# CIN tower with an MLP: order of layer 0's groups, of its loads and of the low weights

### What is the reference?

```python
def _L0_rec_ref(inputs, w0, w1, w2, b0, b1, b2):        # inputs: 256 x 39 x 16
    x0 = xk = inputs
    direct = []
    for idx, (W, b) in enumerate([(w0, b0), (w1, b1), (w2, b2)]):
        z = jnp.einsum('bhd,bkd,hks->bsd', x0, xk, W) + b[None, :, None]
        z = jax.nn.relu(z)                                # 128 maps
        if idx != 2:
            half = z.shape[1] // 2
            xk = z[:, :half, :]
            direct.append(z[:, half:, :])
        else:
            direct.append(z)
    return jnp.sum(jnp.concatenate(direct, axis=1), axis=-1)

e = jnp.stack([tbl_0[ids[:, 0]], ..., tbl_38[ids[:, 38]]], axis=1)   # 512 rows of the batch
z = _L0_rec_ref(e, ...)
h = jnp.concatenate([z, dense_ctx], axis=1)
h = jnp.maximum(h @ W_top1 + b_top1, 0.0)
h = jnp.maximum(h @ W_top2 + b_top2, 0.0)
y = h @ W_top3
```

### Which lines change?

The list of groups has all of layer 0 behind layer 1's last pair. In the first half of a body the second write of the transposed x0, the wait for it, and the loads of `x0a` and the first four `x0b` tiles are issued ahead of the x0rep loads of layer 2's last group; in the second half those x0 loads are issued ahead of all x0rep loads, once layer 0's last product has been made. In the prologue VectorE makes the low weights after layer 0's last product instead of its third, the stacked ones first and the others in falling order of their place, and ScalarE waits only for the first of them.

```diff
--- before.py
+++ after.py
@@ -148,7 +148,7 @@

         one, zero = layer(1, b), layer(0, b + 1)
         assert len(zero) == AHEAD
-        return one[:-1] + zero[:1] + one[-1:] + zero[1:]
+        return one + zero

     def n_tiles(groups, what):
         return sum(what(g.layer, t) for g in groups for t in g.tiles)
@@ -556,29 +556,32 @@
             heads(1)
             rest_of_x0b(1, run, 1)

-            def one_half(run, i, turned):
+            def one_half(run, i, turned, written):

                 b = run.b0 + i
-                for at, (n, g) in enumerate(zip(run.find(2, i), GROUPS[2])):
+                if written:
+                    sp.wait_ge(s_prod, run.products(run.find(0, i + 1)[-1]))
+                    heads(b + 2)
+                groups = list(zip(run.find(2, i), GROUPS[2]))
+                for at, (n, g) in enumerate(groups):
+                    if at + 1 == len(groups) and turned is not None:
+                        write_stage(turned, 1)
+                        sp.wait_ge(s_dram, turned * 128 + 32)
+                        heads(b + 2)
                     sp.wait_ge(s_prod, run.products(n))
                     for t in g:
                         load_x0rep(b + 1, t)
                     if turned is not None and at == STAGE_AT:
                         write_stage(turned, 0)
-                if turned is not None:
-                    write_stage(turned, 1)
-                    sp.wait_ge(s_dram, turned * 128 + 32)

             with nc.Fori(0, BT - 1, engines=[mybir.EngineType.SP], hint_back_edge=True) as bt:
                 run = Run(body, bt)
-                one_half(run, 0, bt + 1)
-                heads(bt * 2 + 2)
+                one_half(run, 0, bt + 1, False)
                 rest_of_x0b(bt * 2 + 2, run, 2)
-                one_half(run, 1, None)
-                heads(bt * 2 + 3)
+                one_half(run, 1, None, True)
                 rest_of_x0b(bt * 2 + 3, run, 3)
             run = Run(tail, BT - 1)
-            one_half(run, 0, None)
+            one_half(run, 0, None, False)


             sp.wait_ge(s_prod, run.products(-1))
@@ -830,7 +833,8 @@
                         c0 = part * MAIN
                         act.activation(y_sb[:, c0:c0 + n], bank[0:1, 0:n], ACT.Copy).then_inc(s_mlp_act, 1)

-            act.wait_ge(s_wlow, N_LOW)
+
+            act.wait_ge(s_wlow, max(len(cut_at) - N_CUT, 0))
             groups(Run(prologue), {})
             with nc.Fori(0, BT - 1, engines=[mybir.EngineType.Activation], hint_back_edge=True) as bt:
                 groups(Run(body, bt), TURN_AT)
@@ -919,13 +923,13 @@
             def low_weights():

                 dve.wait_ge(s_whigh, N_HIGH)
-                for l, t in tiles_of("split"):
+                for l, t in tiles_of("stack"):
+                    dve.tensor_tensor(w_stack_low[:, w_at[l, t], :], raw(l, t, MAPS),
+                                      w_stack[0:MAPS, w_at[l, t], :].bitcast(F32), ALU.subtract).then_inc(s_wlow, 1)
+                for l, t in sorted(tiles_of("split"), key=cut_at.get, reverse=True):
                     r = ROWS[l][t]
                     dve.tensor_tensor(w_low[0:r, w_at[l, t], :], raw(l, t, r),
                                       w_high[0:r, w_at[l, t], :].bitcast(F32), ALU.subtract).then_inc(s_wlow, 1)
-                for l, t in tiles_of("stack"):
-                    dve.tensor_tensor(w_stack_low[:, w_at[l, t], :], raw(l, t, MAPS),
-                                      w_stack[0:MAPS, w_at[l, t], :].bitcast(F32), ALU.subtract).then_inc(s_wlow, 1)

             def sum01(b):
                 dve.wait_ge(s_read[1], (b + 1) * CH)
@@ -1013,7 +1017,7 @@
                         in1 = z[l - 1]
                     in1 = in1.unsqueeze(1).broadcast_to((rows, size, COLS))
                     dve.tensor_tensor(dst, in0, in1, ALU.mult).then_inc(s_prod, 1)
-                    if run.prologue and n == 2:
+                    if run.prologue and n == len(GROUPS[0]):
                         low_weights()
                     for m in range(lows_made, n - LOW_LAG + 1):
                         low_part(run, m)
```

### Where does the old version spend its time?

One profiled execution on the slowest core, in us unless ns is written; L12 is line 12 of the kernel. 1 busy time (PEld: TensorE's weight loads), 2 busy tenths in 40 slices (PEclk: granted clock), 3 DMA queues, 4 the chain that ended last, 5 costly groups with the idle time before them and its releaser, 6 DMA issues.

```text
span 697.4 us, 7619 instructions
## 1 busy us (share of the span) xinstructions
PE 664.3 (95%) x2047; PEld 372.7 (53%) x2047; DVE 566.4 (81%) x339; ACT 242.9 (35%) x314; POOL 403.1 (58%) x239
## 2 busy tenths in 40 slices
PE   6677999999999999999999999999999999999996
PEld 5533544655455555655455555555555546554554
DVE  7664949987899989987898889997899969984560
ACT  1223323441352425241453227240634145323421
POOL 6573986568589784578559974443444415450440
PEclk9777999999999999999999999999999999999998
DMA  7699965995399937986499739985599539940000
GB/s 205 168 243 230 233 211 123 236 253 162 107 233 234 239 91 182 236 209 175 124 230 233 195 86 218 243 205 177 138 239 242 170 82 234 239 114 0 0 1 2
DMA packets 51018, 121.02 MB, mean 174 GB/s; under 512 B 11391, under 2 KB 23001, under 8 KB 50886
## 3 DMA queue, kind: packets, MB, share of 16 engines
q1 hardware_dynamic: 43463, 115.88, 67.0%
q0 software_dynamic: 4320, 1.11, 1.7%
q10 hardware_dynamic: 3212, 3.77, 1.7%
HBM read 118.17 MB, written 4.91 MB: 177 GB/s over the span
## 4 chain that ended last, share of the span: by engine, by line
PE 69%; DVE 8%; DMA 8%; issue 5%; SPq 5%; POOL 2%; ACTq 1%; ACT 1%; DVEq 0%; POOLq 0%
PE banks L1115 65%; DVE prod L1015 5%; DMA x0b<-x_dram 4%; SPq L520 3%; DMA w_rows<-in_L_rec_w_dram 2%; POOL low L624 2%; DVE low L968 1%; DVE low L964 1%; PE banks L1221 1%; DMA x_dram<-turned 1%; ACTq L466 1%; POOL emb L611 1%; PE banks L1215 1%; PE banks L1214 1%; SPq L491 1%
## 5 line engine op out<-in xcount | busy, mean ns | idle before, releaser
L1115 PE MATMUL banks<-prod,w_whole 128*128 128x512 f32 (+1 forms) x928 | 429.3, 599 | 12.4 <-DVE prod L1015 12.4
L1015 DVE TENSOR_TENSOR prod<-x0rep,banks 128x2048 f32<-128x2048 f32 (+1 forms) x161 | 357.4, 2267 | 29.9 <-PE banks L1115 10.7
L624 POOL TENSOR_TENSOR low<-prod,high 128x1024 fp32r<-128x1024 f32 x96 | 239.5, 2497 | 216.6 <-ACT high L795 144.6
L1115 PEld LDWEIGHTS banks<-prod,w_whole 128*128 128x128 f32 (+1 forms) x928 | 176.2, 192 | 180.1 <-issue 157.7
L795 ACT ACTIVATE high<-prod 128x1024 fp32r<-128x1024 f32 x128 | 134.7, 1057 | 233.8 <-DVE prod L1015 196.9
L611 POOL DMA_INDIRECT emb<-in_tbl_dram,ids_sb x135 | 162.8, 1206 | 54.4 <-issue 38.5
L1115 PE MATMUL banks<-high,w_high 128*128 128x512 f32 x256 | 128.9, 584 | 0.0
L1015 DVE TENSOR_TENSOR prod<-x0b,x0a 117x2048 f32<-117x2048 f32 (+1 forms) x28 | 67.8, 2427 | 33.0 <-DMA x0b<-x_dram 32.0
L1115 PE MATMUL banks<-low,w_high 128*128 128x512 f32 x256 | 89.0, 429 | 3.2 <-POOL low L624 2.0
L1115 PE MATMUL banks<-high,w_low 128*128 128x512 f32 x256 | 80.6, 396 | 0.0
L1115 PEld LDWEIGHTS banks<-high,w_high 128*128 128x128 f32 x256 | 48.9, 191 | 58.7 <-issue 55.6
(11 more groups left out here) (79 smaller groups left out, 182.5 us busy)
## 6 DMA issues: line engine op xcount, KB each, us to landing
x0rep<-x_dram SPq DMA_DIRECT2D x312, 256.0 KB, 10.6
x0b<-x_dram SPq DMA_DIRECT2D x49, 468.0 KB
x0a<-x_dram SPq DMA_DIRECT2D x7, 468.0 KB
emb<-in_tbl_dram,ids_sb POOLq DMA_INDIRECT x135
x_dram<-turned SPq DMA_DIRECT2D x24, 78.0 KB
w_cols<-in_L_rec_w_dram ACTq DMA_DIRECT2D x1, 760.5 KB
w_rows<-in_L_rec_w_dram ACTq DMA_DIRECT2D x1, 760.5 KB
w_whole<-in_L_rec_w_dram SPq DMA_DIRECT2D x1, 576.0 KB
```

What stands on the lines that cost most here:

```text
L624: pool.tensor_tensor(low[:, g.low_slot[k], :], prod[:, g.slot + k, :], high[:, g.high_slot[k], :].bitcast(F32), ALU.subtract).then_inc(s_l ...
L1015: dve.tensor_tensor(dst, in0, in1, ALU.mult).then_inc(s_prod, 1)
L1115: mm = pe.matmul(z[l][:, cols], weights, data[:, cols], start=start, stop=stop)
```

### How long did it take before?

| | |
|---|---|
| median of 3 runs | 700.14 us (697.03 to 702.07) |
| profiled execution: time, span | 699.18 us, 697.4 us |
| TensorE matmul busy | 664.3 us (95%) |
| VectorE busy | 566.4 us (81%) |
| GpSimd, ScalarE busy | 403.1 us (58%), 242.9 us (35%) |
| mean granted TensorE clock | 0.98 |
| DMA | 121.02 MB, mean 174 GB/s |

### What was expected?

The prediction took TensorE to bound the steady part, with VectorE's x0b waits mostly hidden. From 700.14 us it summed minus 3, minus 2, plus 3 to 4 to 698 us, range 688 to 708.

### Did it help?

The kernel now needs 1.2% more time.

The changed kernel takes 708.14 us (706.67 to 709.29, five runs) against 700.14 us before (five runs): a ratio of 1.0117, 95% interval 1.0085 to 1.0149. It is slower by a little over 1%. The profiled execution took 707.43 us, with a span of 705.6 us, 8.2 us longer than before.

The account below looks back on a forecast made before the run.

Parts of the forecast that it names:

- VectorE's loss: In the three halves staging the next batch tile: VectorE was to lose some 3 us in each.
- this last term: In the forecast's sum: plus 3 to 4 us, written without a name, after minus 3 and minus 2.
- VectorE's 24.0 us of x0b waits: Between 130 and 640 us: mostly hidden behind products made ahead; TensorE idles only 2.3 us, so it can win a few microseconds.
- The wait for x0rep: Last layer-1 pair, staging half: loads land near 324 us, VectorE arrives at 317.6 us; about 6 us instead of 4.43.
- 9.3 and about 5 us: Staging half: 9.3 us from issue to the product at 321.99 us, about 5 us for what lies behind.
- The pause on TensorE: In each of three staging halves: TensorE was to save its 1.1 us gap, minus 3 in the sum.
- The third product of layer 0: In the staging half: loses one pair of cover (2.3 us), so its wait grows from 1.6 to about 3.5 us.
- The prologue: At the kernel's start: low weights leave layer 0's path; a later x0b wait of 5.44 us stays; 1 to 2 us counted.
- The other halves: Halves that do not stage the next batch tile: said to wait little before the change.
- The strongest way to the other side: Held-back x0rep starves TensorE in every staging half, shorter cover costs 1 us elsewhere: 709 us; slower by over 1%, chance 0.20.

### Why was the prediction wrong?

**What was predicted.** No clear difference: 698 us, within 688 to 708. In the half of each body that stages the next batch tile VectorE was to lose some 3 us, 9 us in the three bodies. The sum took 3 us off because TensorE was to save a pause of 1.1 us in each of these halves, took 2 us off for the prologue, and added 3 to 4 us. The forecast does not say what this last term is; the only loss that it names for it is VectorE's. Measured: 708.14 us, ratio 1.0117.

**The main cause.** In the half of each body that stages the next batch tile, the last four x0rep loads now stand in the queue behind the four x0b tiles, while the pair of layer 1 that needs them comes ahead of every product of layer 0. VectorE stood idle there for 8.2, 10.1 and 5.5 us in the three bodies. With these loads alone put back ahead of the x0 write the kernel took 694.07 us, ratio 0.9943; with them only moved ahead of the four x0b tiles, 693.19 us, ratio 0.9912; and on the kernel before this queue order alone took 705.1 us, ratio 1.0096.

**The step that failed: how much of VectorE's loss reaches the end.** The forecast took TensorE for the bound, on the ground that VectorE's 24.0 us of x0b waits cost TensorE only 2.3 us. So it let only 3 to 4 of VectorE's 9 us through, and set the saved pauses against them. From the start of layer 1's fourth pair to that of layer 2's first product, in the staging half, VectorE took

| body | before | changed | changed, x0rep loads put back |
|---|---|---|---|
| 1 | 39.9 us | 43.6 us | 39.7 us |
| 2 | 40.0 us | 45.1 us | 35.6 us |
| 3 | 38.5 us | 40.5 us | 35.8 us |

that is 3.7, 5.1 and 2.0 us more than before, 10.8 us where 9 were forecast. The changed kernel was 1.6 us ahead at the first of these starts and ended 8.2 us behind, so it lost 9.8 us in between: nearly all of VectorE's loss, and not 3 to 4 of 9 us. That 10.8 us lie near 9 is in part luck. Against the kernel with the x0rep loads put back the changed one took 18.1 us more in these stretches, where the forecast's 6 us of x0rep wait in place of 4.43 us of x0b wait gives 4.7 us for the three; and the rest of the change took 7.3 us off them, where the forecast had counted a loss.

Why the loss reached the end can be read from the chain of waits that ended last, but was not tried apart. In the second body of the kernel before it already ran through VectorE's sums and products and GpSimd's low parts from 336 to 369 us, just where layer 2 begins behind the staging half (start, us, what):

```profile
336.43 0.69 ACT direct L742
...
337.97 1.69 DVE sums L933
339.79 2.29 DVE prod L1015
342.25 1.07 ACT high L795
343.45 2.37 POOL low L624
...
367.12 2.40 POOL low L624
369.56 60.27 PE banks L1115 x172
```

In the changed kernel layer 2 began at 347.32 instead of 339.79 us, 7.5 us later, and TensorE's long run behind the low parts followed 7.1 us later:

```profile
376.62 60.27 PE banks L1119 x172
```

In the first and the third body of the kernel before, the chain passes to VectorE some 13 us after layer 2's start. That VectorE's waits are hidden at their present length does not say that more can be added.

**The wait for x0rep was sized too small.** About 6 us were forecast; 8.2, 10.1 and 5.5 us came. x0a went out nearly as soon as estimated (the write's wait fell from 11.1 to 6.9 us, by 4.2 us where 3 to 4 were forecast). The five x0 loads and the four x0rep loads then took 18.9 us from x0a's issue to the product that needed the last of them (311.17 to 330.08 us), where 15.5 had been allowed (308.5 to 324 us). The terms given for this, 9.3 and about 5 us, add up to 14.3 us, and the first of them, from x0a's issue at 312.33 us to the product at 321.99 us, is 9.7 us by the rows. The Trainium skill, in "DMA: Bandwidth & Descriptors", section "Queues, rings and completion order", says that each DMA engine consumes one queue's descriptors in ring order; the traces agree, as the same four loads landed 10.5 us after their issue behind five x0 loads and 5.5 us behind one.

**The pause on TensorE did not go away.** 1.1 us a half were to be saved, 3 us in all. The kernel before had such a pause in the first two bodies only, 2.3 us together. In the changed kernel TensorE waited 0.5 us for layer 1's last pair and 1.4 us for layer 0's third product in the first body, and in the second the pause grew from 1.13 to 2.43 us, for the pair that had waited for x0rep:

```profile
328.79 3.70 PE L1115 MATMUL banks<-prod,w_whole 117*128 117x512 f32 x8 [1.13 <-DVE prod L1015]
```

```profile
332.50 0.73 PE L1119 MATMUL banks<-low,w_high 128*128 128x512 f32 x2 [2.43 <-DVE prod L1019]
```

Half a microsecond after TensorE came back its clock fell to half. The windows of the changed kernel around it (us; busy us and instructions of TensorE, its weight loads, VectorE, ScalarE and GpSimd; granted clock; DMA share; GB/s):

```profile
331.00:332.00 1.00, 0.00 (x0) 0.00 (x0) 1.00 (x1) 0.00 (x0) 0.70 (x2) 1.00 0.09 8
332.00:333.00 1.00, 0.50 (x2) 0.47 (x3) 1.00 (x2) 0.00 (x0) 0.82 (x1) 1.00 0.07 8
333.00:334.00 1.00, 1.00 (x3) 0.44 (x3) 1.00 (x1) 0.00 (x0) 0.87 (x1) 0.57 0.11 8
334.00:335.00 1.00, 1.00 (x3) 0.48 (x2) 1.00 (x2) 0.00 (x0) 1.00 (x1) 0.50 0.00 0
335.00:336.00 1.00, 1.00 (x2) 0.38 (x2) 1.00 (x1) 0.00 (x0) 0.39 (x1) 0.50 0.00 0
```

**The third product of layer 0** was forecast to wait 3.5 us for lack of cover (the products that VectorE makes while the x0b tiles asked for after the first product are on their way) and waited 4.7, 4.3 and 4.3 us. That was the mechanism, but not a cost of the order of groups as such: with the new order alone on the kernel before, the time was 695.05 us, ratio 0.9941. The forecast counted this order as a loss of cover and missed its gain: layer 0's first product needs x0b one pair later (x0b waits 24.0 to 12.4 us), and four groups instead of three stand between layer 1's end and layer 2's start, which hides the evacuation that VectorE's sums waited for in the loop. That these two are the whole gain of 0.6% was read from the traces and not tried apart.

**The prologue** was to give 1 to 2 us, against a later x0b transfer that does not move. Layer 1's first product did start at 55.99 instead of 62.07 us, 6.1 us sooner, and the layer-0 product that waits for x0b at 102.36 instead of 104.65 us. But with the order of groups changed alone, and the low weights as before, that product stood at 102.75 us; and 0.9 us of the lead was there at layer 0's very first product (33.55 against 34.44 us), ahead of everything that was changed. So no gain of the low weights is shown. The new order with and without the low weights and the second half's early loads came to 0.9943 and 0.9941.

**The other halves** were said to wait little. In the second half of the first body the changed kernel waited 0.96 and 2.44 us for x0rep and 4.0 us at layer 0's third product, and took 39.5 us from layer 1's fourth pair to the next layer 2, against 38.0 us before; in the second and third bodies VectorE waited only 1.2 us for x0b in that half. With the x0rep loads put back that half of the first body had no x0rep wait, and its x0b waits were 0.5 us each.

The strongest way to the other side that was named, 709 us with the held-back x0rep starving TensorE in every staging half, came nearest; it had been given a chance of 0.20. The late x0rep is what happened in all three halves. But TensorE itself waited for that pair only in the first two, 0.5 and 2.4 us, so the 709 us are right in their cause and only in part in their path.

### What carries over to other kernels?

In a queue that serves its loads in order, sort them by when each is needed: a load asked for sooner pushes back whatever is now behind it, and if the order of the work is changed at the same time, the sorting must be done anew. Before a wait is called hidden, look at the chain of waits right behind it; where the chain already runs through the engine that waits, further microseconds there can go to the end. And when several edits come together, try them apart: here one edit gained 0.6%, one cost 1.8% on top of it, and two together showed no effect.

### What did the runs show of the hardware?

A short pause of TensorE can cost more than its length. In the changed kernel it waited 2.43 us (at 330 to 332.5 us), and from 333 us on the granted clock stood at 0.50 to 0.57 of full speed, the level of 1.2 GHz, for about 3 us. After pauses of 1.13 us (kernel before) and 1.40 us (changed kernel) it stayed at 1.00. With the hold-back alone on the kernel before, two pauses of 3.37 and 3.00 us were each followed by eight matmuls in 5.39 us, and one of 1.65 us by the same eight in 3.69 us:

```profile
178.66 5.39 PE L1116 MATMUL banks<-prod,w_whole 117*128 117x512 f32 x8 [3.37 <-DVE prod L1016]
```

```profile
491.33 3.69 PE L1116 MATMUL banks<-prod,w_whole 117*128 117x512 f32 x8 [1.65 <-DVE prod L1016]
```

That is 1.7 us more for the same work, on top of the pause: the clock fell to 0.50 behind the first and stayed at 1.00 behind the second.
